# A convolution and expert layer on one core: the inverse transform taken in four token classes over 128 frequencies

## The chip, the cores and the metric

The kernel runs on one core of a Trainium2 chip. The core has five engines with a program of their own each: TensorE (PE in the profile, its weight loads PEld), VectorE (DVE), ScalarE (ACT), GpSimd (POOL) and SyncE (SP); they meet at semaphores alone. The metric is the device time of one launch in microseconds, the median of three runs.

## The reference, cut to what matters

Eight sequences ("batches") of 512 tokens with 256 channels go through two layers with a layer norm behind each. The first is a gated long convolution, the second a mixture of 16 experts, 4 to each token, with a shared expert beside them:

```python
u = x @ W_in + b_in                       # 256 -> 768
x0, x1, v = split(short_conv(u, 3 taps))
v = causal_fft_conv(v * x1, filter) + bias
x = layernorm(x + (v * x0) @ W_out + b_out)
probs = softmax(x @ gate_w.T); top 4 of 16, weights normalised
moe = sum of 4 experts: (silu(x @ w1.T) * (x @ w3.T)) @ w2.T
shared = (silu(x @ sw1.T) * (x @ sw3.T)) @ sw2.T
out = layernorm(x + moe + shared)
```

The long convolution is done by a transform along the 512 tokens, a product with the filter's transform (256 odd frequencies, a real and an imaginary part) and the inverse transform.

## The kernel before

**Stages.** The batch stage goes over the eight batches one after the other, in `body(i)` of each engine for i = 0 to 8; the last call only ends batch 7. While `body(i)` transforms batch i, it projects batch i+1 and routes batch i-1 to its experts. Each token's row is written four times, by indirect DMAs that POOL issues ("scatters", 16 a batch, 128 rows each), into a table in HBM sorted by expert. The tile stage then reads that table in tiles of 128 rows, runs each through its expert, and a last part sums the parts of each token. No instruction of the last two stages is changed.

**PE in `body(i)`.** In this order: `forward` (forward transform of batch i from `zt`, into four PSUM banks), `project_u(i+1)` (six pieces of 128 channels), `transpose_x1` (the normed batch i-1), the inverse transform (16 products of 128x128 weights with 256 columns, in two frequency halves f, two token classes s (even and odd tokens), two channel halves c and two parts, real and imaginary), `gates` and `shared_in` of batch i-1, `transpose_z(i+1)`, `project_out(i)`, `shared_out`, `ranks`. A float32 product of the program stands in the trace as two rows. The second half of `forward`'s last sums waits until DVE has read the ranks (`dve_slot`), whose PSUM bank it takes over; `project_u` waits for `xT_lo`, which POOL makes.

**DVE in `body(i)`.** `product(i, f)` for both halves: `fold_V` (L1380, L1381, sum and difference of the even and odd tokens' transforms), the complex product with `spec` (L1455 to L1461), and a butterfly (L1469, L1470) into `Y`, the two token classes. Then the short convolution of batch i+1 (`conv`, L1366), `make_z` (L1373), `yx` (L1490: result of the inverse, times x0), `logits`, `top` (the best four experts, `onehot` L1573), `gated`, `residual` (`r` L1628, statistics L1384, `mdiff` L1391 to `var` L1399), `add_shared`, `norm_scales`, `slots` (the rows' places; L1607 sums them, L1610 converts them to integers) and `end_rows`, whose last instruction L1644 on `dest` ends the body.

**POOL in `body(i)`.** Scatters 9 to 13 of batch i-2, a load of `xT_hi`, `add_bias` on `xtok` (L635, once `make_z` is done), scatters 14 to 16, the x0 taps of batch i+1 (`add_tap` L642 and `add_newest` L647, two channel halves; the last of the four waits for `var`), `rest_x` (`xT_lo`, L629, for the projection one body on; it waits for the third step of `slots`) and the first eight scatters of batch i-1, which wait for `end_rows` and for ACT's copies into the rows. `GROUPS` gives the split of the 16.

**ACT in `body(i)`** copies sums out of PSUM, evaluates the short convolution's first taps, the exponentials and gates, and fills the rows that are scattered (`fill_rows`, four copies).

The order is written out by hand on every engine. SP's loads of inputs stand off the steps that are spoken of here.

## Time and profile before

| | |
|---|---|
| three runs | 583.88, 586.5, 589.33 us, median 586.5 us |
| the profiled execution | 583.63 us, of which the span from first to last instruction is 581.8 us |
| busy in the span | PE 526.4, DVE 459.2, ACT 372.7, POOL 374.4 us |
| mean granted TensorE clock | 0.955 of full |
| 16 scatters of batches 0 to 6 | 112 instructions, 956 ns at the least, median 1020 ns, 1969 ns at the most |

The batch stage takes from the start to about 330 us, the tile stage the rest. "Busy" counts instructions of an engine; the waits of one engine for another, and the time that an instruction sits in the engine before it can read or write, are seen in the waits and in instructions that take longer than their like.

### The profile page before, as it was taken

To read this page: it belongs to the slowest core of one execution; us is meant where nothing else is said; L and a number is where in the kernel's file an instruction comes from. 1 tells how busy PE (TensorE), PEld (TensorE's weight loads), DVE (VectorE), ACT (ScalarE), POOL (GpSimd) and SP (SyncE) were. 2 spreads that over 40 slices of the span, in tenths; PEclk is the share of its full clock that TensorE was granted. 3 is DMA by queue.
4 is the path that set the end of the run, shared out by engine and by line. 5 is a ranking of instruction groups with operands and counts; after the bars stand their busy time and mean duration, and the time that the engine had idled before them with its cause. 6 is when DMAs were issued, how large, how long until landed. Compare 5 with 4: busy or idle time off the path is not lost.

```text
span 581.8 us, 11124 instructions
## 1 busy us (share of the span) xinstructions
PE 526.4 (90%) x3164; PEld 459.6 (79%) x3165; DVE 459.2 (79%) x1063; ACT 372.7 (64%) x769; POOL 374.4 (64%) x337
## 2 busy tenths in 40 slices
PE   5999999999999999999887399999999998999675
PEld 2788888877778778787665399999999897988643
DVE  5868897989989899897889875555555788887855
ACT  3737476838668386584609156777777766876653
POOL 0172224786877878778676877777676667677740
PEclk9999999999999999999796699999999989999967
DMA  7639221562533424322983966666568979999986
GB/s 235 221 78 392 74 73 61 201 196 93 151 101 128 127 82 145 108 90 84 328 288 94 295 214 190 202 202 196 182 190 252 337 260 350 303 310 361 347 311 199
DMA packets 72375, 117.10 MB, mean 201 GB/s; under 512 B 10006, under 2 KB 54103, under 8 KB 72026
## 3 DMA queue, kind: packets, MB, share of 16 engines
q1 hardware_dynamic: 43114, 62.38, 35.0%
q0 software_dynamic: 21136, 45.76, 22.9%
q10 hardware_dynamic: 8080, 8.41, 4.1%
q8 instruction: 22, 0.36, 0.3%
q14 instruction: 23, 0.19, 0.1%
HBM read 72.87 MB, written 47.87 MB: 208 GB/s over the span
## 4 chain that ended last, share of the span: by engine, by line
PE 60%; DVE 21%; DMA 9%; issue 4%; ACT 3%; SPq 1%; POOL 1%; POOLq 0%; ACTq 0%; DVEq 0%
PE bank L884 9%; PE bank L793 8%; PE bank L981 6%; PE bank L983 6%; PE bank L982 6%; DMA xt<-expert_rows 4%; PE bank L825 4%; PE bank L771 4%; PE bank L1031 4%; PE bank L941 4%; DMA token_parts<-ty,goes 3%; DVE slot L1610 2%; PE bank L1004 2%; DVE stats L1384 2%; PE bank L933 2%
## 5 line engine op out<-in xcount | busy, mean ns | idle before, releaser
L740 POOL DMA_INDIRECT token_parts<-ty,goes x144 | 143.7, 998 | 59.5 <-issue 31.1
L714 POOL DMA_INDIRECT expert_rows<-row,slot x112 | 128.3, 1145 | 46.1 <-issue 30.7
L981 PE MATMUL bank<-w_hi,xtT_hi 128*128 x288 | 87.9, 305 | 8.8 <-DVE xtT_lo L1713 8.8
L983 PE MATMUL bank<-w_hi,xtT_lo 128*128 x288 | 81.7, 284 | 0.0
L982 PE MATMUL bank<-w_lo,xtT_hi 128*128 x288 | 81.5, 283 | 0.0
L771 PE MATMUL bank<-zt,mats 128*128 128x256 f32 x256 | 58.4, 383 | 5.1 <-DVE slot L1610 5.1
L981 PEld LDWEIGHTS bank<-w_hi,xtT_hi 128*128 128x128 f32 x288 | 55.2, 192 | 9.1 <-issue 9.0
L1251 ACT ACTIVATE ty<-bank,xt 128x256 f32<-128x256 f32 x144 | 60.5, 473 | 0.1
L884 PE MATMUL bank<-mats,Y 128*128 128x256 f32 x256 | 58.9, 390 | 1.3 <-DVE Y L1470 1.3
L771 PEld LDWEIGHTS bank<-zt,mats 128*128 128x128 f32 x256 | 47.8, 190 | 13.2 <-DVE slot L1610 7.1
L1713 DVE TENSOR_TENSOR xtT_lo<-bank,xtT_hi 128x512 fp32r<-128x512 f32 x72 | 49.5, 688 | 11.0 <-ACT xtT_hi L1240 10.7
L884 PEld LDWEIGHTS bank<-mats,Y 128*128 128x128 f32 x256 | 49.6, 196 | 8.4 <-issue 1.4
L982 PEld LDWEIGHTS bank<-w_lo,xtT_hi 128*128 128x128 f32 x288 | 55.6, 193 | 0.1
L983 PEld LDWEIGHTS bank<-w_hi,xtT_lo 128*128 128x128 f32 x288 | 55.3, 192 | 0.0
L1698 DVE TENSOR_TENSOR taT_lo<-bank,taT_hi 128x256 fp32r<-128x256 f32 x72 | 30.2, 419 | 29.4 <-ACT taT_hi L1227 27.6
L981 PE MATMUL bank<-w_hi,taT_hi 128*128 x144 | 47.0, 327 | 5.5 <-DVE taT_lo L1698 5.5
L1233 ACT ACTIVATE tsl<-bank 128x256 f32<-128x256 f32 x72 | 28.0, 389 | 37.0 <-PE bank L983 36.5
L1240 ACT CAST xtT_hi<-bank 128x512 fp32r<-128x512 f32 x72 | 42.5, 591 | 9.1 <-PE bank L1031 6.4
L1031 PE MATMUL bank<-ident,xt 128*128 128x128 f32 x288 | 44.3, 275 | 2.8 <-DMA xt<-expert_rows 2.8
L1118 ACT ACTIVATE up<-bank,chan 128x512 f32<-128x512 f32 x48 | 33.1, 689 | 19.9 <-PE bank L793 16.5
L983 PE MATMUL bank<-w_hi,taT_lo 128*128 x144 | 40.9, 284 | 0.0
L982 PE MATMUL bank<-w_lo,taT_hi 128*128 x144 | 40.7, 283 | 0.0
(211 smaller groups left out, 1342.6 us busy)
## 6 DMA issues: line engine op xcount, KB each, us to landing
xt<-expert_rows SPq DMA_DIRECT2D x144, 129.0 KB, 3.0
row<-token_parts SPq DMA_DIRECT2D x21, 640.0 KB, 6.3
row_last<-token_parts SPq DMA_DIRECT2D x7, 640.0 KB
xT<-in_xT SPq DMA_DIRECT2D x8, 512.0 KB, 4.3
xtok<-in_x SPq DMA_DIRECT2D x8, 512.0 KB, 3.4
w_hi<-in_w POOLq DMA_DIRECT2D x1, 4096.0 KB, 17.0
w_lo<-in_w SPq DMA_DIRECT2D x4, 1024.0 KB, 12.1
xT_hi<-in_xT POOLq DMA_DIRECT2D x7, 512.0 KB, 4.6
```

The lines of the kernel that those rows point to most:

```text
L714: pool.indirect_dma_start(out=rows_d, out_offset=bass.IndirectOffsetOnAxis(ap=slot[q][:, n:n + 1], axis=0), in_=src[:, n // TOPK, n % TOPK ...
L740: pool.indirect_dma_start(out=parts_d, out_offset=bass.IndirectOffsetOnAxis(ap=goes[:, q_ * UNROLL + u:q_ * UNROLL + u + 1].bitcast(U32), ...
L771: mm = te_.matmul(ps[:, part * D:(part + 1) * D], fwd[:, 2 * s + t, part * NF * P + f * P:part * NF * P + (f + 1) * P], src[:, 2 * s + t, ...
L793: mm = te_.matmul(bank[n % 2][:, :], w[:, c, m * P:(m + 1) * P], x[:, c, :], start=(c == 0 and part == 0), stop=(c == DC - 1 and part == 2))
L884: mm = te_.matmul(bank[4 + c][:, s * 2 * P:(s + 1) * 2 * P], Y[:, f, s, part * D + c * P:part * D + (c + 1) * P], inv[:, part * NF + f, s ...
L981: te_.matmul(ps, x_hi, w_hi, start=first, stop=False)
L982: te_.matmul(ps, x_hi, w_lo, start=False, stop=False)
L983: return te_.matmul(ps, x_lo, w_hi, start=False, stop=last)
L1031: mm = te_.transpose(bank[j % 2][:, (a * DC + c) * P:(a * DC + c + 1) * P], xt[:, at, c * P:(c + 1) * P], ident[:, :])
L1240: sc.copy(xtT_hi[:, v % 2, :, :, :].rearrange("p a c t -> p (a c t)"), bank[v % 2][:, :]).then_inc(t_xhi, 1)
L1251: sc.activation(ty[:, u, :], bank[6 + v % 2][:, n * D:(n + 1) * D], ACT.Identity, scale=xt[:, q_ * UNROLL + u, D:D + 1]).then_inc(t_yc, 1)
L1713: ve.tensor_tensor(xtT_lo[:, v % 2, :, :, :].rearrange("p a c t -> p (a c t)"), bank[v % 2][:, :], xtT_hi[:, v % 2, :, :, :].rearrange("p ...
```

## The change

The inverse transform works on four token classes (token number modulo 4) and 128 frequencies in place of two classes and 256. To that end DVE does a second butterfly between the two frequency halves: f=1's sum and difference are written back into `prod`, and two more instructions of 128x1024 elements, a sum and a difference, make `Y`. On PE each of the 16 products has 128 columns in place of 256, and the frequency halves no longer add up in PSUM. The forward matrix has its second half of frequencies in reverse order, and the inverse matrix is a half as large.

On PE, `gates` (into bank 7) and `shared_in` now stand ahead of the inverse, and `transpose_x1` (into banks 4 and 5) between the fourth and the fifth piece of the projection. On DVE, `logits` stand ahead of `make_z`; the sum in `slots` writes integers itself, without a conversion, and `cuts` is written in four batches alone; the loop over batches is written out. On POOL, 15 scatters stand ahead of `add_bias` and one behind it, the last `add_newest` no longer waits for `var`, and `rest_x` waits for the end of `end_rows` in place of the third step of `slots`. On ACT, rows 3 and 4 are filled between the two copies of `copy_even`, the second of which comes before the norm's scaling, and x1's transposes are copied inside the short convolution.

```diff
-GROUPS = (range(8), range(8, 13), range(13, TT * TOPK))
+GROUPS = (range(8), range(8, 15), range(15, TT * TOPK))
...
@@ -88,9 +89,12 @@
-    ang = np.pi * np.outer(n, 2 * np.arange(L // 2) + 1) / (2 * L)
+    k = np.arange(P)
+    ang = np.pi * np.outer(n, 2 * np.concatenate([k, L // 2 - 1 - k]) + 1) / (2 * L)
     fwd = np.concatenate([np.cos(ang), -np.sin(ang)], 1)
-    inv = np.concatenate([np.cos(ang.T), -np.sin(ang.T)], 0) / L
+    out_at = np.arange(L).reshape(P, QUAD).T.reshape(-1)
+    ang = np.pi * np.outer(2 * k + 1, out_at) / (2 * L)
+    inv = np.concatenate([np.cos(ang), -np.sin(ang)], 0) / L
...
-            Y = ab_("Y", [P, NF, 2, 2 * D])
-            mats = ab_("mats", [P, TT + 2 * NF, L])
+            Y = ab_("Y", [P, 2, 2, 2 * D])
+            mats = ab_("mats", [P, TT + 2, L])
             fwd, inv = mats[:, 0:TT, :], mats[:, TT:, :]
...
+            if is_end(i):
+                return c
+            return 4 + c if has_this(i) else 6 + c
 
         def zT_bank(i):
...
@@ -681,13 +686,12 @@
                     add_tap(i + 1, 1 - q, 0)
                     add_newest(i + 1, 1 - q, 0)
                     add_tap(i + 1, 1 - q, 1)
-                    pool.wait_ge(ln_var, i + 1)
                     add_newest(i + 1, 1 - q, 1)
                 if two_next(i):
                     if is0(i):
                         pool.wait_ge(ln_nmr, 1)
                     else:
-                        pool.wait_ge(dve_slot, SLOT_N * (i - 1) + 3)
+                        pool.wait_ge(dve_row, 3 * i)
                     rest_x(i + 2)
                 if not is0(i):
 
...
                 if has_next(i):
-                    project_u(i + 1)
+                    project_u(i + 1, range(VC))
                 if not is0(i):
                     transpose_x1(i, q)
-                    if is_end(i):
-                        gates(i)
-                if has_this(i):
-
-                    after(pe_e, dve_r, 2 * i)
-                    for f in range(NF):
-                        pe_e.wait_ge(dve_Y, 2 * (NF * i + f + 1))
-                        for c in range(DC):
-                            for s in range(2):
-                                for part in range(2):
-                                    mm = te_.matmul(bank[4 + c][:, s * 2 * P:(s + 1) * 2 * P],
-                                                    Y[:, f, s, part * D + c * P:part * D + (c + 1) * P],
-                                                    inv[:, part * NF + f, s * 2 * P:(s + 1) * 2 * P],
-                                                    start=(f + s + part == 0), stop=(f == NF - 1 and s + part == 2))
-                            if f == NF - 1:
-                                mm.then_inc(pe_y, 1)
-                if is_end(i):
-                    ranks(i, 6)
-                    project_out(i)
-                    shared_in(i)
-                elif not has_this(i):
+                if has_next(i):
+                    project_u(i + 1, range(VC, UC))
+                if not has_this(i):
                     gates(i, 4)
                     shared_out(i - 1)
                     shared_in(i)
                     ranks(i, 5)
                 elif not is0(i):
-                    gates(i)
+                    gates(i, 0 if is_end(i) else 7)
                     shared_in(i)
+                if has_this(i):
+                    inverse(i)
+                if is_end(i):
+                    ranks(i, 6)
...
+
+
+                after(pe_e, dve_r, 2 * i)
+                for at, r in enumerate((3, 0, 1, 2)):
+                    if at < 2:
+                        pe_e.wait_ge(dve_Y, YN * (i + 1) - 1 + at)
+                    for c in range(DC):
+                        for part in range(2):
+                            kind = (part, 1, 1 - part, 0)[r]
+                            mm = te_.matmul(bank[4 + c][:, r * P:(r + 1) * P],
+                                            Y[:, kind, r % 2, part * D + c * P:part * D + (c + 1) * P],
+                                            inv[:, part, r * P:(r + 1) * P], start=(part == 0), stop=(part == 1))
+                        if at == QUAD - 1:
+                            mm.then_inc(pe_y, 1)
+
             def transpose_x1(i, q):
 
                 pe_e.wait_ge(act_x1, TT * i)
                 if is_end(i):
...
@@ -926,8 +933,7 @@
 
                 pe_e.wait_ge(act_x1T, 2 * i)
                 if has_next(i):
-                    pe_e.wait_ge(act_u, UC * (i + 2))
-                    after(pe_e, dve_acc, 2 * (i - 1))
+                    pe_e.wait_ge(act_even, NF * (i + 1))
                 for t in range(TT):
                     for c in range(DC):
                         mm = te_.matmul(bank[to][:, t * E:(t + 1) * E], x1T[:, c, t * P:(t + 1) * P],
@@ -936,6 +942,8 @@
 
             def shared_in(i):
 
+                if has_this(i):
+                    pe_e.wait_ge(dve_V, 2 * NF * i + 2)
                 for n in range(2):
                     for c in range(DC):
...
                 pe_e.wait_ge(dve_lg, 2 * i)
+                if has_next(i):
+                    pe_e.wait_ge(act_u, UC * (i + 2))
+                    after(pe_e, dve_acc, 2 * (i - 1))
                 for t in range(TT):
                     mm = te_.matmul(bank[to + t // 2][:, (t % 2) * D:(t % 2 + 1) * D], aT[:, t * P:(t + 1) * P],
...
                     if n:
                         first_tap(n - 1)
+                    if between and n == VC - 1:
+                        between()
                     if is0(i) and n in (0, 3):
                         net_sin(n // 3)
                 first_tap(UC - 1)
 
             def x0_taps(i):
 
-                after(act, dve_Y, 2 * NF * i)
+                after(act, dve_Y, YN * i)
                 for n in range(VC, UC):
                     sc.activation(prodA[:, n - VC, :], up[n][:, 1:L + 1], ACT.Identity, scale=tap(1, ORDER[n])).then_inc(act_tap, 1)
...
@@ -1160,6 +1179,9 @@
             def body(i, q, h):
                 if has_this(i):
                     copy_even(i, 0, pe_fwd, act_even)
+                    if not (is0(i) or is1(i)):
+                        fill_rows(i - 2, q, range(2, TT))
+                    copy_even(i, 1, pe_fwd, act_even)
                 if not is0(i):
 
                     act.wait_ge(ln_nmr, i)
@@ -1169,16 +1191,12 @@
                                       scale=rstd[:, t:t + 1]).then_inc(act_x1, 1)
                 if not has_this(i):
                     fill_rows(i - 2, q, range(2))
-                if has_this(i):
-                    copy_even(i, 1, pe_fwd, act_even)
                 if has_this(i) and not (is0(i) or is1(i)):
                     store_acc(i - 2, q)
                 if has_next(i):
-                    short_conv(i + 1, 1 - q)
-                if not is0(i):
-                    for c in range(DC):
...
                     sc.activation(sd[:, :], var[:, :], ACT.Sqrt).then_inc(ln_sd, 1)
                 if not is0(i) and has_next(i):
-                    fill_rows(i - 1, 1 - q)
+                    fill_rows(i - 1, 1 - q, range(2))
...
+                if f == 0:
+                    to0, to1 = (split(Y[:, 1, :, :])[:, s, :, :] for s in range(2))
+                else:
+                    to0, to1 = prod[:, :, 0, D:], prod[:, ::-1, 1, D:]
+                ve.tensor_tensor(to0, at0, at1, ALU.add).then_inc(dve_Y, 1)
+                ve.tensor_tensor(to1, at0, at1, ALU.subtract).then_inc(dve_Y, 1)
+                if f:
+                    near, far = split(Y[:, 1, :, :]), prod[:, :, :, D:].rearrange("p h s d -> p s h d")
+                    dve.wait_ge(dve_Y, YN * i + 4)
+                    ve.tensor_tensor(split(Y[:, 0, :, :]), near, far, ALU.add).then_inc(dve_Y, 1)
+                    dve.wait_ge(dve_Y, YN * i + 5)
+                    ve.tensor_tensor(near, near, far, ALU.subtract).then_inc(dve_Y, 1)
 
             def body(i, q, h):
                 if has_this(i):
...
@@ -1478,6 +1505,8 @@
                 if has_next(i):
                     for n in range(0, VC, 2):
                         conv(i + 1, n)
+                    if not is0(i):
+                        logits(i, 7)
                     make_z(i + 1)
                 if is_end(i):
                     top(i)
...
-                                 axis=AXX, op=ALU.add).then_inc(dve_slot, 1)
-                dve.wait_ge(dve_slot, n0 + 4)
-                ve.tensor_copy(slot[1 - q][:, :], slot_f[:, :]).then_inc(dve_slot, 1)
-                late = i - CUTS[-2] if isinstance(i, int) else -1
-                if q == 1 and late < 0:
-                    ve.tensor_copy(cuts[:, 0:2, :], cuts[:, 2:3, :].broadcast_to([P, 2, E])).then_inc(cut_made, 1)
-                    dve.wait_ge(cut_made, 2 * h + 1)
-                    dve.wait_ge(dve_slot, n0 + 2)
-                    ve.tensor_copy(cuts[:, 2:, :], base[:, :].unsqueeze(1).broadcast_to([P, NCLASS - 2, E])).then_inc(cut_made, 1)
-                if 0 <= late < 2:
-                    dve.wait_ge(cut_made, CUTS[-3] + 1 + late)
-                    ve.tensor_copy(cuts[:, 3 + late:, :], base[:, :].unsqueeze(1).broadcast_to([P, NCLASS - 3 - late, E])
-                                   ).then_inc(cut_made, 1)
+                ve.tensor_reduce(out=slot[1 - q][:, :], in_=onehot[:, :, :, :].rearrange("p t k e -> p (t k) e"),
+                                 axis=AXX, op=ALU.max).then_inc(dve_slot, 1)
+                if i in CUTS:
+                    n = CUTS.index(i)
+                    at = n + 1 if n else 0
+                    after(dve, cut_made, n)
+                    ve.tensor_copy(cuts[:, at:, :], base[:, :].unsqueeze(1).broadcast_to([P, NCLASS - at, E])).then_inc(cut_made, 1)
 
             def residual(i):
 
```

**DVE**, from the second butterfly step of `product(i, 1)` to `top`, before:

```order
L1455 TENSOR_TENSOR prod<-V,spec 128x1024
L1456 TENSOR_TENSOR prod<-V,spec 128x1024
L1459 TENSOR_TENSOR prod<-prod 128x2x256
L1461 TENSOR_TENSOR prod<-prod 128x2x256
L1469 TENSOR_TENSOR Y<-prod 128x512
L1470 TENSOR_TENSOR Y<-prod 128x512
L1366 SCALAR_TENSOR_TENSOR vc<-up,chan,vc 128x512 x4
L1366 SCALAR_TENSOR_TENSOR x1c<-up,chan,x1c 128x512 x4
L1373 TENSOR_TENSOR vc<-vc,x1c 128x512 x2
L1490 SCALAR_TENSOR_TENSOR yx<-bank,chan,x_0 128x512 x2
L1555 TENSOR_REDUCE lmax<-bank 128x4
L1557 TENSOR_TENSOR lg<-bank,lmax 128x64
```

and now:

```order
L1490 TENSOR_TENSOR prod<-prod 128x2x256
L1491 TENSOR_TENSOR prod<-prod 128x2x256
L1495 TENSOR_TENSOR Y<-Y,prod 128x1024
L1497 TENSOR_TENSOR Y<-Y,prod 128x1024
L1384 SCALAR_TENSOR_TENSOR vc<-up,chan,vc 128x512 x4
L1384 SCALAR_TENSOR_TENSOR x1c<-up,chan,x1c 128x512 x4
L1583 TENSOR_REDUCE lmax<-bank 128x4
L1585 TENSOR_TENSOR lg<-bank,lmax 128x64
L1391 TENSOR_TENSOR vc<-vc,x1c 128x512 x2
L1519 SCALAR_TENSOR_TENSOR yx<-bank,chan,x_0 128x512 x2
L1594 MAX m<-ex 128x8 x4
```

L1490 and L1491 are now the first butterfly, into `prod`, L1495 and L1497 the second one; `logits` (L1583, L1585) have moved ahead of `make_z` (L1391), and `top` (L1594) follows `yx` (L1519) at once.

**PE**, from the transposes of x1 to `project_out`, before:

```order
L921 MATMUL bank<-ident,x_0 128x128 x8
L128 REGISTER_ALU
L880 ISA
L884 MATMUL bank<-mats,Y 128x256 x8
L880 ISA
L884 MATMUL bank<-mats,Y 128x256 x8
L929 ISA
L933 MATMUL bank<-gate,x1T 128x16 x8
L941 MATMUL bank<-x1T,sw 128x512 x4
L808 REGISTER_ALU
L815 MATMUL bank<-ident,vc 128x128 x8
L825 MATMUL bank<-w_out,yx 128x256 x8
```

and now, from `gates` on (the transposes and the last two pieces of the projection stand ahead):

```order
L939 MATMUL bank<-gate,x1T 128x16 x8
L946 REGISTER_ALU
L949 MATMUL bank<-x1T,sw 128x512 x4
L907 REGISTER_ALU
L911 MATMUL bank<-mats,Y 128x128 x16
L812 ISA
L132 REGISTER_ALU
L819 MATMUL bank<-ident,vc 128x128 x8
L829 MATMUL bank<-w_out,yx 128x256 x8
L958 REGISTER_ALU
L961 MATMUL bank<-sw,aT 128x256 x4
```

The inverse (L884, now L911) has moved behind `gates` and `shared_in` (L939, L949) and stands directly ahead of `transpose_z` (L819); it is as many products, of 128 columns each.

**POOL**, from the ninth scatter of a batch to the first of the next, with the semaphores waited for, before:

```order
L714 DMA expert_rows<-row,slot 69632x258 [waits pe_x1T]
L714 DMA expert_rows<-row,slot 69632x258 x4
L623 DMA xT_hi<-in_xT 128x2x512 [waits pe_u]
L635 TENSOR_TENSOR xtok<-xtok,bout 128x1024 [waits ld_xtok,dve_z]
L714 DMA expert_rows<-row,slot 69632x258 x3
L642 TENSOR_TENSOR x_1<-x_1,prod 128x512 [waits act_tap]
L647 TENSOR_TENSOR x_1<-x_1,up 128x512 [waits pool_conv]
L642 TENSOR_TENSOR x_1<-x_1,prod 128x512 [waits act_tap]
L647 TENSOR_TENSOR x_1<-x_1,up 128x512 [waits pool_conv,ln_var]
L629 TENSOR_TENSOR xT_lo<-xT,xT_hi 128x1024 [waits ld_xhi,ld_xT,dve_slot]
L714 DMA expert_rows<-row,slot 69632x258 [waits act_row,dve_slot,dve_row]
```

and now:

```order
L718 DMA expert_rows<-row,slot 69632x258 [waits pe_x1T]
L718 DMA expert_rows<-row,slot 69632x258 x6
L628 DMA xT_hi<-in_xT 128x2x512 [waits pe_u]
L640 TENSOR_TENSOR xtok<-xtok,bout 128x1024 [waits ld_xtok,dve_z]
L718 DMA expert_rows<-row,slot 69632x258
L647 TENSOR_TENSOR x_1<-x_1,prod 128x512 [waits act_tap]
L652 TENSOR_TENSOR x_1<-x_1,up 128x512 [waits pool_conv]
L647 TENSOR_TENSOR x_1<-x_1,prod 128x512 [waits act_tap]
L652 TENSOR_TENSOR x_1<-x_1,up 128x512 [waits pool_conv]
L634 TENSOR_TENSOR xT_lo<-xT,xT_hi 128x1024 [waits ld_xhi,ld_xT,dve_row]
L718 DMA expert_rows<-row,slot 69632x258 [waits act_row,dve_slot,dve_row]
```

Two scatters have moved from behind `xtok` (`add_bias`) to ahead of it, the last `up` step has lost its wait for `ln_var`, and `xT_lo` (`rest_x`) waits for `dve_row`, the end of DVE's body.

## Rows read from the trace of the kernel before

**Rows 1.** DVE timeline of a batch: start us, us, engine, line, op, out<-in, count.
```profile
167.20 0.16 DVE L1399 SCALAR_TENSOR_TENSOR var<-mdiff,var 128x4 f32<-128x4 f32 x1
...
170.02 1.98 DVE L1610 CAST slot<-slot_f 128x16 uint32<-128x16 f32 x1
...
172.52 0.18 DVE L1644 TENSOR_SCALAR dest<-dest 128x16 int32<-128x16 int32 x1
...
175.09 1.22 DVE L1456 TENSOR_TENSOR prod<-V,spec 128x1024 f32<-128x1024 f32 x1
...
191.33 1.41 DVE L1490 SCALAR_TENSOR_TENSOR yx<-bank,chan,x 128x512 f32<-128x512 f32 x2
...
194.90 0.78 DVE L1573 TENSOR_TENSOR onehot<-eidx,i 128x256 f32<-128x256 f32 x1
...
201.85 0.98 DVE L1391 TENSOR_TENSOR mdiff<-stats 128x4 f32<-128x4 f32 x1
```

**Rows 2.** POOL timeline, from the same batch into the next.
```profile
169.61 2.36 POOL L629 TENSOR_TENSOR xT_lo<-xT,xT_hi 128x1024 fp32r<-128x1024 f32 x1 [1.07 <-DVE onehot L1604]
173.50 0.98 POOL L714 DMA_INDIRECT expert_rows<-row,slot  x1 [1.54 <-DVE dest L1644]
...
190.69 1.56 POOL L714 DMA_INDIRECT expert_rows<-row,slot  x1 [0.31 <-issue]
...
193.01 2.38 POOL L635 TENSOR_TENSOR xtok<-xtok,bout 128x1024 f32<-128x1024 f32 x1
...
199.14 1.28 POOL L642 TENSOR_TENSOR x<-x,prod 128x512 f32<-128x512 f32 x1
...
201.54 1.27 POOL L642 TENSOR_TENSOR x<-x,prod 128x512 f32<-128x512 f32 x1
203.46 1.09 POOL L647 TENSOR_TENSOR x<-x,up 128x512 f32<-128x512 f32 x1 [0.65 <-DVE var L1399]
```

**Rows 3.** DVE timeline, end of the norm statistics of batch 1.
```profile
95.36 0.16 DVE L1399 SCALAR_TENSOR_TENSOR var<-mdiff,var 128x4 f32<-128x4 f32 x1
```

**Rows 4.** DVE timeline, the same step of batch 6.
```profile
274.33 0.16 DVE L1399 SCALAR_TENSOR_TENSOR var<-mdiff,var 128x4 f32<-128x4 f32 x1
```

**Rows 5.** Waits in 91 to 270 us: who waited for whom, total us, times, longest.
```profile
DVE r L1628 <- PE bank L825: 12.5, 11, 1.5
...
POOL x L647 <- DVE var L1399: 8.1, 5, 5.5
...
PE bank L771 <- DVE slot L1610: 5.1, 5, 1.3
```

**Rows 6.** PE timeline, same batch.
```profile
182.95 7.07 PE L884 MATMUL bank<-mats,Y 128*128 128x256 f32 x32
189.86 1.85 PE L933 MATMUL bank<-gate,x1T 128*128 128x16 f32 x16
```

**Rows 7.** DVE timeline, start of batch 1.
```profile
63.48 0.70 DVE L1406 SCALAR_TENSOR_TENSOR nmr<-msum,rstd 128x4 f32<-128x4 f32 x1
...
65.41 2.29 DVE L1455 TENSOR_TENSOR prod<-V,spec 128x1024 f32<-128x1024 f32 x1
```

**Rows 8.** POOL timeline, batch 7 and after.
```profile
297.20 1.00 POOL L714 DMA_INDIRECT expert_rows<-row,slot  x1 [0.30 <-issue]
298.22 2.36 POOL L635 TENSOR_TENSOR xtok<-xtok,bout 128x1024 f32<-128x1024 f32 x1
...
326.03 1.97 POOL L714 DMA_INDIRECT expert_rows<-row,slot  x1 [0.30 <-issue]
```

**Rows 9.** DVE timeline, batch 7 and after.
```profile
300.67 1.29 DVE L1628 TENSOR_TENSOR r<-bank,xtok 128x512 f32<-128x512 f32 x2
...
325.95 4.62 DVE L1548 TENSOR_TENSOR w_lo<-w_lo,w_hi 128x1024 fp32r<-128x1024 f32 x4
```

**Rows 10.** Windows: stretch, length, busy us of PE, PEld, DVE, ACT, POOL, granted clock, DMA.
```profile
281.00:284.20 3.20, 2.45 (x20) 2.22 (x21) 3.20 (x5) 2.80 (x4) 2.90 (x2) 1.00 0.96 299
284.20:291.00 6.80, 5.47 (x17) 4.46 (x17) 6.73 (x12) 1.54 (x2) 5.28 (x6) 0.50 1.08 381
```

42 lines of the change are left out of this document (22 added, 20 removed).

## The prediction

> **What bounds the kernel now.** I read the waits first, then the timelines of DVE and POOL over one batch, then TensorE's. The batch stage is the only one that the change touches. There the end of the norm statistics (`var`) of batch 1 starts at 95.36 and that of batch 6 at 274.33 us [rows 3, 4]: five periods in 178.97 us, 35.8 us each. TensorE looks full, but in every period it waits 1.0 us (5.1 us in 5 times) for DVE's `slots`, and DVE waits 12.5 us in 11 times, some 2.5 a period, for `project_out` [rows 5]. No engine alone sets the 35.8.
>
> What closes the loop is POOL with DVE. In the timelines [rows 1, 2] the reader is to see pairs of ends: the conversion L1610 takes 1.98 us and ends at 172.00, when POOL's `xT_lo` (169.61 + 2.36) ends at 171.97; `mdiff` takes 0.98 us and ends at 202.83, when the third x0 tap (201.54 + 1.27) ends at 202.81; `onehot` takes 0.78 us across the end of `add_bias` (193.01 + 2.38 = 195.39). Their like take 0.16 to 0.4 us. So a DVE instruction of this kind stands still until POOL's tensor step is over. POOL's own chain, from the end of `dest` (172.52 + 0.18 = 172.70): first scatter after 0.8 us; 12 starts of 1.43 us to the 13th at 190.69; that one and the load of `xT_hi` to 193.01; `add_bias` to 195.39; three scatters to 199.14; three tap steps to 202.81. That is 30.1 us after `dest`. Then `mdiff` ends, `var` 0.5 us later, and the next `dest` 5.3 us behind `var` (167.36 to 172.70). 30.1 + 0.5 + 5.3 = 35.9: the period.
>
> **The change, part by part.**
>
> *Inverse on TensorE.* 32 rows take 182.95 to 189.86, 6.91 us or 0.216 each [rows 6]. A row of 128 columns is not cheaper than a half of that, 0.108, and not dearer than a row of `gates`, whose 16 columns leave the weight load as its cost: 1.85 us for 16, 0.116. I take 0.112, as the two ends are near: 3.6 us, 3.3 less. TensorE could do a period in 35.8 - 1.0 - 3.3 = 31.5 us. Since it does not close the loop, this buys waits, not time: it will be idle between the end of the inverse and `make_z`. It also waits for `xT_lo`, which now ends 2.4 us behind `dest`, before the projection; with 4 us of slack that costs nothing.
>
> *Second butterfly.* Two instructions of 1024 elements, each as L1456: 1.22 us [rows 1], 2.5 us with the step between dependent ones. They stand ahead of `conv`, so `make_z`, `yx` and all behind are later by that on DVE.
>
> *DVE alone.* Of the 35.8 us, 2.5 are waits for `project_out`; 1.8 is the stall of L1610, 0.8 that of `mdiff`, 0.4 that of `onehot`: 30.3 remain. The butterfly adds 2.5. `xT_lo` now starts at the end of `dest` and so meets L1455 instead of the conversion; batch 1 has that meeting already: L1455 takes 2.29 us there [rows 7] for about 1.22, so 1.1. That is 33.9 us, below the loop. The earlier `logits`, `gates` and `shared_in` fill waits that DVE no longer has.
>
> *The loop.* Ahead of it: `xT_lo` (0.08 + 2.36) now lies between `dest` and the first scatter, which comes 0.2 to 0.8 us behind it in place of 0.8 behind `dest`: +1.8 to +2.4. Two scatters moved from one side of `add_bias` to the other: nothing to +0.3 (1.25 each behind, 1.43 ahead). The butterfly beside the scatters: next to DVE's subtractions of the same size a scatter takes 1.97 us for 1.0 [rows 8, 9]; two such instructions hold one scatter or none: 0 to +1.0, I take +0.2, as next to L1455 and L1456 the mean start was 1.43 and not 2.27. Behind it: without conversion and stall, and without the copies of `cuts` in most batches, `dest` ends some 3.1 us after `var` and not 5.3: -2.2. The last tap step no longer waits for `var`; that frees POOL, which then waits for `dest` anyway: 0. Sum -0.4 to +1.5, taken as +0.2: 36.0 us. Five periods: **+1.0**.
>
> *Batches 0 and 1*, where no scatter runs. In batch 0 `yx`, `project_out` and the residual follow DVE: +2.5. L1406, stalled to 0.70 us by the tap that waited for `var` [rows 7], falls back to 0.16: -0.5. In batch 1 the butterfly (+2.5) takes the place of two waits for `project_out` (some 2.3 by the mean of rows 5); `onehot` may now meet a tap step of 1.27 us, at a distance of 0.1 us in my layout: -0.5 to +0.6. I take **+1.7** at batch 1's `var`, bounds +0.8 and +2.6.
>
> *Batch 7.* Its residual starts at 300.67, as `add_bias` ends (298.22 + 2.36 = 300.58) [rows 8, 9]. Now two more scatters stand ahead of `add_bias`; they follow each other there by 1.27 us: +2.5. ACT's second pair of row copies, behind one more copy, +0.5; the shorter way to `dest`, -0.1. DVE works nearly without a pause from there to the tile stage, so it is carried to the end: **+2.9**. At the least 0, if `project_out` had come later anyway and the scatters run faster.
>
> Sum +1.7 + 1.0 + 2.9 = +5.6 us against the profiled execution's 583.6 us: 589.2. That execution lies 2.9 us below the median 586.5, so the median is forecast at **592.1 us**, 0.95% above. A difference under 1% (580.6 to 592.4) cannot be told from no change: the three runs of the kernel before lie 5.4 us apart. The forecast's own range is 588 to 598.
>
> **The rivals.**
>
> *DVE sets the period* (faster). It decides if the scatters start 2.1 us sooner in sum, as with 14 starts at the 1.27 us of batch 7 in place of 1.43; then `add_bias` and the taps are over before `onehot` and `mdiff`, and 33.9 us stand. 5 x (33.9 - 35.8) = -9.5; with +1.7 and +2.9 it is -4.9, 581.6 us; with nothing lost at the end, 577. For it: POOL's own work is the same. Against: DVE's two-input steps, which stretch the scatters, get more.
>
> *The last tap step slips in* (slower). `mdiff` is followed by three more small steps up to `var`. Before, the last `add_newest` (1.09 us, [rows 2]) waited for `var` and could not come between. Now it may start once the third tap has ended, and hold the rest of them up: up to +1.1 a period, five times, 597.6 us. It decides from the point where DVE reaches `mdiff` before the third tap ends, which in my layout is the case by 0.6 us. No row shows who goes first. The Trainium skill (SBUF — State Buffer, the section on SBUF's two separate sides) says that VectorE's instructions with two SBUF inputs and GpSimd's share a port pair as an exclusive lock, held by whichever starts first for the whole instruction; the stalls above agree in ending with POOL's step. By that rule the step would hold `var` up for its full length.
>
> *The clock falls* (slower). In 281.0 to 284.2 us TensorE was busy for 2.45 of 3.2 us, in transposes and `gates`, and from 284.2 on the granted clock is 0.50, the lower of its two levels, for 6.8 us [rows 10]. Between inverse and `project_out` there will be 3.9 us with but 1 us of transposes. At half clock `project_out` takes 3.5 us more; of that DVE, which has `top` to do, sees 1 to 2 us: 597 to 602 us. Against it: waits of 1 to 1.3 us left the clock at 1.00 before.
>
> *It does not do what it says.* If the stall of L1610 came with writing integers, the sum that now writes them would keep it: +1.8 a period, 601 us. The common end with `xT_lo` speaks against.
>
> **How the numbers follow.** Forecast 0.40, two thirds of it within 1%, the rest above (0.27 and 0.13). DVE sets the period 0.28: 0.19 faster by over 1%, 0.09 within. Last tap step 0.10, clock 0.09, integers 0.03: slower. Left over 0.10, mostly a gain whose place I do not see (0.06 faster, 0.04 within). Sums: faster 0.25, within 1% 0.40, slower 0.35. The range of 8 in 10 goes from 575, a little under the DVE case without loss at the end, to 601.
>
> **What would show it.** Right: the inverse's 32 rows take 3.5 to 3.8 us; from `var` to `var` 35.8 to 36.6 us; `mdiff` and `onehot` still end with POOL's steps; L1455 takes 2.2 us or so in each batch; batch 7's residual starts as `add_bias` ends, later than before. TensorE has gaps of 2 us and more ahead of `transpose_z`. Wrong: a period near 34 us with `mdiff` at 0.16 us (DVE sets it), starts of scatters under 1.35 us in the mean, small steps behind `mdiff` of 1 us (the tap slipped in), or a granted clock of 0.50 between 62 and 270 us.

## The result and the profile after

The changed kernel takes 595.98 us (median of ten runs, 593.2 to 598.23), the kernel before 584.17 us beside it (ten runs, 579.97 to 589.33): a ratio of **1.0206, 95% interval 1.0172 to 1.0240**, slower by 12 us. The forecast was 592.0 us, 575 to 601; the time lies in the range, above the forecast by 4 us and above the bound of 1%. The profiled execution took 596.44 us with a span of 594.6 us, 12.8 us above the span of before.

The page of the changed kernel; busy us, share of the span and count of each engine:

```profile
span 594.6 us, 11114 instructions
PE 519.6 (87%) x3164; PEld 452.4 (76%) x3165; DVE 484.1 (81%) x1067; ACT 373.4 (63%) x769; POOL 376.9 (63%) x337
```

PE has lost 6.8 us and DVE has gained 24.9; POOL, which by the experiments below closes the loop, has gained 2.5. The inverse did become shorter, and what follows it waits. PE's timeline in a steady batch (start us, us, engine, line, op, out<-in):

```profile
157.68 3.73 PE L911 MATMUL bank<-mats,Y 128*128 128x128 f32 x32
163.41 1.73 PE L819 MATMUL bank<-ident,vc 128*128 128x128 f32 x8 [2.01 <-DVE vc L1391]
```

3.73 us for 7.07 [rows 6], and then 2.0 us of waiting for `make_z`. DVE's timeline of the same batch:

```profile
165.84 2.98 DVE L1601 TENSOR_TENSOR onehot<-eidx,i 128x256 f32<-128x256 f32 x1
...
172.71 0.72 DVE L1409 TENSOR_TENSOR mdiff<-stats 128x4 f32<-128x4 f32 x1
...
173.62 1.02 DVE L1415 TENSOR_SCALAR var<-var 128x4 f32<-128x4 f32 x1
174.68 0.17 DVE L1417 SCALAR_TENSOR_TENSOR var<-mdiff,var 128x4 f32<-128x4 f32 x1
...
177.04 0.42 DVE L1635 TENSOR_REDUCE slot<-onehot 128x16 uint32<-128x256 f32 x1
...
177.79 0.17 DVE L1665 TENSOR_SCALAR dest<-dest 128x16 int32<-128x16 int32 x1
```

And POOL's, up to the scatters of the next batch:

```profile
166.15 2.38 POOL L640 TENSOR_TENSOR xtok<-xtok,bout 128x1024 f32<-128x1024 f32 x1
...
172.15 1.27 POOL L647 TENSOR_TENSOR x<-x,prod 128x512 f32<-128x512 f32 x1
173.49 1.12 POOL L652 TENSOR_TENSOR x<-x,up 128x512 f32<-128x512 f32 x1
178.04 2.37 POOL L634 TENSOR_TENSOR xT_lo<-xT,xT_hi 128x1024 fp32r<-128x1024 f32 x1 [3.42 <-DVE dest L1665]
180.56 1.79 POOL L718 DMA_INDIRECT expert_rows<-row,slot  x1
...
191.76 1.56 POOL L718 DMA_INDIRECT expert_rows<-row,slot  x1 [0.30 <-issue]
```

The reader is to set these beside [rows 1] and [rows 2]. The third tap ends at 173.42 and `mdiff` with it, as before. But then the last `add_newest` runs, from 173.49 to 174.61, and the small step L1415, 0.17 us of work, takes 1.02 us and ends at 174.64. After `dest` come 0.08 us, `xT_lo`, 0.15 us and then the first scatter, 2.60 us behind the end of `dest` where it was 0.80.

`var` of batches 1 and 6 (DVE timeline), against 95.36 and 274.33 [rows 3, 4]:

```profile
100.17 0.16 DVE L1417 SCALAR_TENSOR_TENSOR var<-mdiff,var 128x4 f32<-128x4 f32 x1
...
285.79 0.16 DVE L1417 SCALAR_TENSOR_TENSOR var<-mdiff,var 128x4 f32<-128x4 f32 x1
```

185.6 us for 179.0: five periods of 37.1 in place of 35.8 us (four of 37.2 to 37.3, and the last, into batch 6, 36.5). So of the 12.8 us, 4.8 are there at batch 1's `var`, 6.7 come in the five periods, 2.7 in batch 7, and 1.4 are given back behind it. That last part, from batch 7's `var` to the end, lies between 275.2 and 283.6 us over the traces shown here, so the 1.4 us is no gain of the change.

### The profile page after: what moved, and what is told of

It reads as the page before. It is cut to its first block and busy times, and to the rows that moved or that the text cites. A ratio compares the mean times of both kernels' runs of the same rounds, so it can differ in the third digit from the quotient of the medians.

```text
span 594.6 us, 11114 instructions
## 1 busy us (share of the span) xinstructions
PE 519.6 (87%) x3164; PEld 452.4 (76%) x3165; DVE 484.1 (81%) x1067; ACT 373.4 (63%) x769; POOL 376.9 (63%) x337
## 3 DMA queue, kind: packets, MB, share of 16 engines
q1 hardware_dynamic: 42858, 61.86, 33.9%
q0 software_dynamic: 21136, 45.76, 22.2%
## 5 line engine op out<-in xcount | busy, mean ns | idle before, releaser
L718 POOL DMA_INDIRECT expert_rows<-row,slot x112 | 131.2, 1171 | 44.3 <-issue 31.7
L1720 DVE TENSOR_TENSOR taT_lo<-bank,taT_hi 128x256 fp32r<-128x256 f32 x72 | 30.2, 419 | 30.4 <-ACT taT_hi L1245 29.6
L1251 ACT ACTIVATE tsl<-bank 128x256 f32<-128x256 f32 x72 | 28.0, 389 | 34.5 <-PE bank L994 34.4
L1220 ACT ACTIVATE sd<-var 128x4 f32<-128x4 f32 x8 | 1.6, 205 | 68.4 <-DVE var L1417 68.4
L797 PE MATMUL bank<-xT_hi,w_in_hi 128*128 128x512 f32 x94 | 38.7, 412 | 4.1 <-POOL xT_lo L634 4.1
```

Source lines behind the costliest of these rows:

```text
L718: pool.indirect_dma_start(out=rows_d, out_offset=bass.IndirectOffsetOnAxis(ap=slot[q][:, n:n + 1], axis=0), in_=src[:, n // TOPK, n % TOPK ...
L797: mm = te_.matmul(bank[n % 2][:, :], w[:, c, m * P:(m + 1) * P], x[:, c, :], start=(c == 0 and part == 0), stop=(c == DC - 1 and part == 2))
```

## The experiments

Three theories were set against each other. **Theory 1**: POOL's chain with DVE's stalls closes the loop, and the last tap step that slips in between `mdiff` and `var` is the largest part of the loss. **Theory 2**: the granted clock, which now falls in nearly every batch. **Theory 3**: DVE's added work, the second butterfly. All times of whole kernels are medians; the ratios are against the kernel before, run on the same chip in the same session. Periods are read from one trace each.

### The wait put back: a_lnvar

```diff
                     add_tap(i + 1, 1 - q, 1)
+                    pool.wait_ge(ln_var, i + 1)
                     add_newest(i + 1, 1 - q, 1)
```

> The changed kernel with one wait put back: POOL's last add_newest waits for var again, as in the kernel before. Theory 1 (POOL's chain closes the loop and the last tap step slips in between mdiff and var): the small step L1415 falls from 1.02 us to about 0.2, var to var from 37.3 to about 36.4 us, and POOL, which has 3.4 us of waiting for dest, loses nothing; some six periods, -5 us, about 591. Theory 2 (the fallen clock makes the loss) and theory 3 (the second butterfly on DVE makes it): 595 to 597, and the period stays 37.3.

593.11 us, ratio 1.0167 (1.0091 to 1.0243). DVE's timeline (lines are one higher):

```profile
171.36 0.73 DVE L1410 TENSOR_TENSOR mdiff<-stats 128x4 f32<-128x4 f32 x1
...
172.27 0.17 DVE L1416 TENSOR_SCALAR var<-var 128x4 f32<-128x4 f32 x1
172.48 0.16 DVE L1418 SCALAR_TENSOR_TENSOR var<-mdiff,var 128x4 f32<-128x4 f32 x1
```

and POOL's:

```profile
172.72 1.09 POOL L652 TENSOR_TENSOR x<-x,up 128x512 f32<-128x512 f32 x1 [0.65 <-DVE var L1418]
175.84 2.37 POOL L634 TENSOR_TENSOR xT_lo<-xT,xT_hi 128x1024 fp32r<-128x1024 f32 x1 [2.02 <-DVE dest L1666]
```

The step is back at 0.17 us and the period at 36.4: 0.85 us a period, as theory 1 says, and POOL still waits 2.0 us for `dest`. The five periods give 4.2 us in the trace, of the 5 that were expected. The median falls by 2.9 only, and the interval of the ratio overlaps that of the changed kernel: that the gain is real is read from the small step and from the periods, which agree with one another, and not from the whole time. In this trace batches 1 and 7 and the part behind them are 0.4, 0.6 and 0.8 us longer and the start 0.9 us shorter. A wait had been taken away that cost nothing and kept an instruction out of a bad place.

### The clock: a_fill and a_fill9

```diff
                 if has_this(i):
                     inverse(i)
+                    fill(18)
...
+            def fill(n, to=6):
+
+                for _ in range(n):
+                    te_.matmul(bank[to][:, 0:P], fwd[:, 0, 0:P], inv[:, 0, 0:P], start=True, stop=True)
```

(9 in a_fill9, and in each as many into bank 4 ahead of the inverse of batch 0).

> The changed kernel with 18 more matmuls of 128 columns, whose result nobody reads, between the inverse and transpose_z in every batch, and 18 ahead of the inverse in batch 0, so that TensorE has no 2 us gap there. Theory 2 (clock): the stretches of 3.4 us at a granted clock of 0.50 between 51 and 277 us are gone; var of batches 0 and 1 come 1.5 to 2 us sooner each (-3 to -4 us, about 592), and if the steady batches lose by it too, another -1 a period (586). Theory 1: the clock counts in batches 0 and 1 alone, the period stays 37.3 us. Theory 3: no change, 596.

> As a_fill with half as much filling: there one matmul showed as two rows, so that the 18 took 4.2 us, twice the gap, and held transpose_z and project_out up by as much as the full clock gave back. 9 matmuls (18 rows, 2.1 us) now fill the gap and no more. Theory 2 (clock): the stretches at 0.50 between 51 and 277 us are gone, project_out takes 3.6 us, the first residual of batch 0 comes at 61.5 us instead of 62.8, that of batch 1 1 to 2 us sooner against batch 0's var; -2 to -4 us in all, 592 to 594, the steady period stays 37.3 since r does not wait for project_out there. Theory 1 alone: 596.

a_fill: 599.7 us, 1.0272 (1.0195 to 1.0350). a_fill9: 598.25 us, 1.0268 (1.0206 to 1.0329). Both lie above what any of the theories had put down. Windows of the steady batches (stretch, length, busy us of PE, PEld, DVE, ACT, POOL, granted clock, DMA), first of the changed kernel:

```profile
104.00:286.00 182.00, 165.93 (x835) 134.63 (x834) 178.85 (x351) 118.46 (x176) 144.19 (x114) 0.95 0.37 122
163.90:167.30 3.40, 3.40 (x13) 2.95 (x12) 3.33 (x17) 2.83 (x4) 3.09 (x4) 0.50 0.33 94
```

then of a_fill9:

```profile
104.00:286.00 182.00, 169.04 (x926) 138.81 (x925) 179.07 (x350) 118.33 (x176) 144.48 (x114) 1.00 0.37 122
```

The stretches at 0.50 are gone from the steady batches, the granted clock is 1.00 there, and the period is 37.2 to 37.3 us as before the filling. In the steady batches the clock costs nothing: `r` starts as soon as DVE has done the step ahead of it. Theory 2 is out for the 6.7 us. For batch 0 the two kernels settle nothing: a_fill held `transpose_z` up for longer than the gap was, and in a_fill9, whose start was 1.0 us later, 1.55 us of gap stayed open and `project_out` ran at 0.58 again. Neither says anything of batch 7, where the clock falls behind a gap that lies ahead of the transposes, and not where the filling stands.

### DVE's part and POOL's part: a_nobfly and a_nobias

```diff
 # a_nobfly
-                    ve.tensor_tensor(split(Y[:, 0, :, :]), near, far, ALU.add).then_inc(dve_Y, 1)
...
-                    ve.tensor_tensor(near, near, far, ALU.subtract).then_inc(dve_Y, 1)
 # a_nobias
-                nc.gpsimd.tensor_tensor(out=xtok[:, :, :], in0=xtok[:, :, :],
-                                        in1=bout[:, :].unsqueeze(1).broadcast_to([P, TT, D]),
-                                        op=ALU.add).then_inc(pool_xb, 1)
+                pool.sem_inc(pool_xb, 1)
```

> The changed kernel without its second butterfly: L1495 and L1497 are left out and the inverse multiplies the first butterfly's results, so that DVE has 2.5 us less a batch and the output is not the transform's. Theory 3 (DVE's added work makes the loss): -2.5 us in each of eight batches, about 577. Theory 1: DVE gets to mdiff 2.5 us sooner, ahead of the third tap's end, so that var is out before the tap steps; then POOL's own chain from xT_lo to the last add_newest (34.0 us behind dest) or DVE's remaining stalls close the loop: a period of 34 to 36 us, 578 to 588. Batches 0 and 1: -2.5 each in theory 3, -1 to -2.5 in theory 1.

> The changed kernel without POOL's add_bias (2.4 us; b_out is not added, the wait for xtok's load stays). Theory 1 (POOL's chain closes the loop): scatters and taps behind it come 2.4 us sooner, onehot falls from 2.98 to about 0.4 us, mdiff still ends with the third tap, period 37.3 to 34.9 or 35.5, -11 to -14 us: 582 to 585; batch 7's residual starts sooner by some 1 to 2.4 us. Theory 3 (DVE's own work sets the period): DVE gains only what onehot's stall cost, 2.6 us at most, and mdiff no longer ends with a tap. Theory 2 (clock): 596.

a_nobfly: 586.74 us, 1.0062 (1.0026 to 1.0098). `var` of batch 0 comes 2.3 us sooner and of batch 1 5.7 us sooner than in the changed kernel: 2.3 and another 3.4 us, for a butterfly of 2.5 us in each. But the five periods are 35.9, 36.4, 36.6, 37.4 and 35.0 us: shorter by 0.9 in the mean for 2.5 us of DVE work taken away. DVE's timeline in batch 3, and then in batch 5:

```profile
164.45 0.83 DVE L1409 TENSOR_TENSOR mdiff<-stats 128x4 f32<-128x4 f32 x1
...
165.28 1.23 DVE L1411 TENSOR_TENSOR var<-stats 128x4 f32<-128x4 f32 x1
...
238.76 0.74 DVE L1409 TENSOR_TENSOR mdiff<-stats 128x4 f32<-128x4 f32 x1
...
239.69 1.02 DVE L1415 TENSOR_SCALAR var<-var 128x4 f32<-128x4 f32 x1
```

In batch 5 the same step is held by the last tap. In batches 2, 3, 4 and 6 DVE comes sooner, and for nothing: `mdiff` ends with the second tap step, the sum L1411 with the third (166.50 and 166.48 us in batch 3). Theory 3 fails for the loop and holds for the two batches without scatters.

a_nobias: 583.37 us, 0.9976 (0.9928 to 1.0024). 2.4 us of POOL taken away give 1.9 a period in the mean (35.0 to 35.5). `onehot` takes 0.39 us for 2.98:

```profile
198.20 0.39 DVE L1599 TENSOR_TENSOR onehot<-eidx,i 128x256 f32<-128x256 f32 x1
...
200.48 0.69 DVE L1647 TENSOR_TENSOR r<-bank,xtok 128x512 f32<-128x512 f32 x1 [0.67 <-PE bank L827]
202.10 0.69 DVE L1647 TENSOR_TENSOR r<-bank,xtok 128x512 f32<-128x512 f32 x1 [0.94 <-PE bank L827]
```

Two engines with about as much to shed, 2.4 and 2.5 us, and a return of 1.9 from the one and 0.9 from the other: POOL closes the loop, as theory 1 has it. One thing could spoil the comparison: a_nobias takes `onehot`'s stall of 2.6 us off DVE as well. But that stall is gone in a_groups below too (0.39 to 0.40 us), where POOL has as much to do as in the changed kernel, and the five periods there are 36.9 us in the mean for 37.1. And what is late next is `project_out` again, on which DVE now waits.

### The scatters moved: a_groups

```diff
-GROUPS = (range(8), range(8, 15), range(15, TT * TOPK))
+GROUPS = (range(8), range(8, 13), range(13, TT * TOPK))
```

> The changed kernel with GROUPS as in the kernel before (8, 5 and 3 scatters in place of 8, 7 and 1). Theory 1 with the prediction's step for batch 7: two scatters fewer stand ahead of add_bias of batch 7, which ends some 2.5 us sooner, at about 312.3 us of the trace; its residual then waits for project_out and starts 2.0 to 2.4 us sooner; the steady period stays at 37.0 to 37.3 us; about -2.2 us, 593.7. Rival (the scatters ahead of add_bias cost in every batch, since DVE's two-input work stretches them there): -0.2 to -0.3 a period as well, 592.

596.18 us, 1.0198 (1.0144 to 1.0252): no gain that can be told from the changed kernel, for an expected 2.2 us. Its periods are 37.2 to 37.9 us and one of 34.8. DVE in batch 7, first of the changed kernel:

```profile
314.87 1.29 DVE L1649 TENSOR_TENSOR r<-bank,xtok 128x512 f32<-128x512 f32 x2 [3.09 <-POOL xtok L640]
```

then of a_groups:

```profile
310.74 0.68 DVE L1649 TENSOR_TENSOR r<-bank,xtok 128x512 f32<-128x512 f32 x1
312.14 0.69 DVE L1649 TENSOR_TENSOR r<-bank,xtok 128x512 f32<-128x512 f32 x1 [0.72 <-PE bank L829]
```

`add_bias` did end sooner (310.0, with a batch 6 that was 2.8 us sooner, so 2.0 us net), but the second half of `r` then waits for `project_out`, and from batch 6's `var` to batch 7's it is 31.85 us for 32.39. Taking the moved scatters back gives 0.5 us in batch 7, not 2.5. (The traced execution lies 4 us above the median, all of it behind batch 7's `var`, which comes 3.3 us sooner than in the changed kernel.)

### A shorter way from `var` to the scatters: a_comb and b_int_gate

```diff
 # a_comb: the wait of a_lnvar, and in both:
+                    row_gates(i - 1)               # the product of the gates, first step of end_rows
                     slots(i, q, h, 6)
-                    end_rows(i - 1)
+                    end_rows(i - 1, False)
 # a_comb, POOL
-                        pool.wait_ge(dve_row, 3 * i)
+                        pool.wait_ge(dve_slot, SLOT_N * (i - 1) + 3)
                     rest_x(i + 2)
 # b_int_gate: the kernel before, sum without conversion
-                ve.tensor_reduce(out=slot_f[:, :], ..., op=ALU.add)
-                ve.tensor_copy(slot[1 - q][:, :], slot_f[:, :])
+                ve.tensor_reduce(out=slot[1 - q][:, :], ..., op=ALU.max)
```

> The changed kernel with three edits: the last add_newest waits for var again; xT_lo starts behind the third step of slots, as in the kernel before, and not behind dest; the multiplication of the gates into the rows (two SBUF inputs) stands ahead of slots and not behind, where xT_lo would hold it up. Theory 1 (the chain dest, xT_lo, scatters, add_bias, scatters, taps, var, slots is the loop): 36.4 us of a_lnvar less the part of xT_lo that now lies beside the sum and the dest steps, 0.9 to 1.7: a period of 34.7 to 35.5 us, about 582 to 587. Rival (DVE's own work sets the period once the POOL chain is short): 33.9 of the prediction's sum plus onehot's larger stall of 2.0, so 35.9 or more, 589 and up.

> The kernel before with two edits, one of them a part of the change: the sum over the experts writes the integer slots itself (no conversion), and the multiplication of the gates stands ahead of slots. No second butterfly, no new inverse. Theory 1: sum and dest no longer wait for xT_lo, and the first scatter starts as xT_lo ends (2.5 us behind the third step of slots) and not 1.5 us later: period 35.9 to 34.5 or 35.1 us, 575 to 579. Rival (TensorE closes the loop at 35.8 less its waits for slots): the waits for slots shrink by as much and 34.8 us stand. Theory 3 (DVE): -1.8 a period, the stall, 571.

The reduction takes the maximum in place of the sum, as the changed kernel does; of each 16 numbers that it goes over, all but one are 0, so the result is the same.

Both missed: a_comb 590.73 us, 1.0171 (1.0108 to 1.0234), a period of 36.0 for an expected 34.7 to 35.5; b_int_gate 582.07 us, 0.9995 (0.9970 to 1.0021), periods of 35.6 to 35.9 for an expected 34.5 to 35.1. DVE of b_int_gate:

```profile
205.01 0.42 DVE L1608 TENSOR_REDUCE slot<-onehot 128x16 uint32<-128x256 f32 x1
205.35 2.11 DVE L1645 COPY row<-dest 128x16 int32<-128x16 int32 x1
```

POOL of the same kernel:

```profile
205.06 2.36 POOL L629 TENSOR_TENSOR xT_lo<-xT,xT_hi 128x1024 fp32r<-128x1024 f32 x1 [1.16 <-DVE onehot L1605]
208.47 0.98 POOL L714 DMA_INDIRECT expert_rows<-row,slot  x1 [1.05 <-DVE dest L1648]
```

The sum runs beside `xT_lo` without a stall; the copy of 16 numbers behind it takes over the whole stall of the conversion, and ends with `xT_lo`. In batches that write `cuts`, that copy takes 2.1 us instead. In a_comb the same copy takes 2.11 us and ends 0.04 us behind `xT_lo`. The expected gain turned into a new wait one instruction on.

### Versions that avoid it: b_rows, b_rows_bias, a_rows_bias, a_comb_bias

```diff
 # b_rows: the kernel before, integer sum, and
+                    end_rows(i - 1)
                     slots(i, q, h, 6)
-                    end_rows(i - 1)
 # b_rows_bias, a_rows_bias also: POOL's add_bias left out, in residual (DVE)
+                ve.tensor_tensor(xtok[:, :, :], xtok[:, :, :], bout[:, :].unsqueeze(1).broadcast_to([P, TT, D]),
+                                 ALU.add).then_inc(pool_xb, 1)
 # a_rows_bias: in the changed kernel, with GROUPS of a_groups and the waits of a_comb
 # a_comb_bias: in a_comb, b_out on PE in project_out
+                    mm = te_.matmul(bank[4 + t // 2][:, (t % 2) * D:(t % 2 + 1) * D], ones[0:1, :], bout[0:1, :],
+                                    start=False, stop=True)
```

> The kernel before with the sum writing integers itself and all three steps of end_rows (gates, row numbers, dest) ahead of slots. b_int_gate had shown that the next copy between SBUF tiles (the row numbers, or cuts) takes over the conversion's stall of 2.1 us. Theory 1 with that: POOL now waits for nothing that stands behind xT_lo's start but the sum of 0.42 us; xT_lo starts 0.35 us later, the first scatter 0.15 us behind its end and not 0.8 behind dest; period 35.7 to 35.1 us, -0.5 a period, about 578 to 580. Rival (TensorE closes this loop): 35.7 stays, 582.

> As b_rows, with the addition of b_out moved from POOL to DVE (1.22 us ahead of the residual, where DVE waits for project_out). Theory 1: POOL's chain is 2.4 us shorter, onehot's stall is gone; then TensorE's own 34.8 us (35.8 less its 1.0 us of waits) close the loop: period 34.8 to 35.1, batch 7 sooner by 1 to 2 us; 574 to 578. Rival (POOL is not what closes the loop, DVE is): DVE has 1.2 us more and loses 0.4 of a stall, so +0.8 a period, 587.

> The changed kernel with the same edits: the last add_newest waits for var, GROUPS 8, 5 and 3, end_rows ahead of slots and xT_lo behind the third step of slots, b_out added on DVE. What the two inverse transforms are worth when POOL's chain is short: TensorE alone takes 31.5 us here against 34.8 in b_rows_bias, DVE alone 33.9 less the stall in L1455 plus 1.2, some 34.2 us. Theory 1: period 34.2 to 35.0; batches 0 and 1 keep their +3 to +4 us (butterfly twice, one clock stretch), so 576 to 582, not below b_rows_bias. Rival (TensorE's saving pays once POOL is out of the way): period under 34 us and a time below b_rows_bias.

> As a_comb, and the addition of b_out is taken from POOL to TensorE: project_out gets one more matmul with a contraction of 1 for each token tile (ones by b_out), 8 rows of 256 columns, 1 to 2 us. Theory 1: POOL's chain is 2.4 us shorter and onehot's stall is gone; a_nobias fell by 2.0 a period, so 33 to 33.9 us, where DVE's own 31 to 32 us or TensorE's 31.5 + 1.5 come next: 570 to 578 us. Rival (the added matmuls lengthen the way from yx to r in batches 0, 1 and 7, and TensorE closes the loop): 34 us and more, 580.

b_rows: 581.3 us, 0.9986 (0.9948 to 1.0024), periods of 35.3 and 35.8 by turns: the first scatter starts 0.16 us behind `xT_lo`, but the gain of 0.3 a period, for an expected 0.5, is too small for its time to be told from before.

b_rows_bias: **576.96 us, 0.9869 (0.9814 to 0.9925)**, faster than both kernels. a_rows_bias: 589.26 us, 1.0102 (1.0040 to 1.0164), above the expected 576 to 582. Windows from batch 1's `var` to batch 5's, of b_rows_bias:

```profile
95.50:236.00 140.50, 139.87 (x681) 115.24 (x680) 132.78 (x289) 97.11 (x144) 109.47 (x88) 1.00 0.42 136
```

and of a_rows_bias:

```profile
100.20:241.80 141.60, 130.81 (x685) 107.71 (x684) 138.70 (x295) 97.33 (x144) 108.17 (x88) 0.99 0.42 135
```

With POOL's chain shortened, PE is busy for 139.87 of 140.5 us in b_rows_bias: 35.1 us a period, and by its busy time TensorE closes the loop. There the shorter inverse ought to pay; in a_rows_bias PE has indeed 9 us less, but DVE is busy for 138.70 of 141.6 us. The butterfly has moved the bound, not lowered it: four periods of 35.1 us against 35.4 (one of them 36.4 in a_rows_bias), with the late start of batches 0 and 1 on top (batch 1's `var` comes at 100.0 us for 95.3). Of the 12.3 us between the two medians the two traces show 8.0: that of a_rows_bias is the fastest of its four executions, and what the others lose no trace shows.

a_comb_bias failed: 629.16 us (612 to 634, and the trace is of the slowest). PE's timeline of `project_out`:

```profile
225.39 1.22 PE L823 MATMUL bank<-bout,ones 1*128 1x256 f32 x2
226.54 2.08 PE L820 MATMUL bank<-w_out,yx 128*128 128x256 f32 x4
```

and the window around it:

```profile
222.00:240.00 18.00, 17.86 (x46) 10.83 (x46) 9.89 (x34) 4.34 (x7) 7.21 (x7) 0.53 0.26 76
```

The eight added rows take 2.8 us even at full clock (0.69 for two, from 105.11 us of the same timeline), and in every other batch of this trace the granted clock is low, 0.53 in this window of 18 us; there the period is 43.6 us, and 38.0 in the others. Why it falls there the runs don't say.

## Why the prediction was right or wrong

**In the sum.**

| term | forecast | measured in the trace |
|---|---|---|
| `var` of batch 1 | +1.7 | +4.8 |
| five periods | +1.0 | +6.7 |
| batch 7 | +2.9 | +2.7 |
| behind it | 0 | -1.4 |
| sum | +5.6 | +12.8 |

The base was off as well: the median of three runs of before, 586.5 us, became 584.17 with ten, so the forecast in the form of a ratio (592.1 / 586.5 = 1.0095) stands further from 1.0206 than 592 from 596. It was +5.6 us forecast and +12 measured; that 596 lies near 592 and inside a range of 575 to 601 owes something to luck with the base and to the width of the range.

**What bounds the kernel: right.** POOL's chain with DVE's stalls closed the loop before and after. For the changed kernel a_nobias against a_nobfly shows it; for the kernel before, b_rows_bias against b_rows, where 2.4 us off POOL and 1.2 more on DVE make the kernel faster, if by 0.4 a period only, as TensorE stands close behind. The inverse takes 3.73 us (forecast 3.5 to 3.8) and buys waits, as said. Behind the wait of 2.0 us the granted clock stands at its lower level for 3.4 us in nearly every steady batch, and that cost nothing there (a_fill9).

**The loop: its largest step failed.** "The last tap step no longer waits for `var`; that frees POOL, which then waits for `dest` anyway: 0" should have been +0.85: the step slipped in, as the second rival had it at 10%. That rival's own condition, DVE at `mdiff` before the third tap ends, was put at 0.6 us in the forecast's own layout and so was met by the forecast itself: it should have carried most of the chance. The rule drawn on for it (the Trainium skill, SBUF — State Buffer, the section on SBUF's two separate sides: whichever starts first holds the pair for the whole instruction) agrees in that the held step ends 0.03 us behind the tap. But not every step was held up: the tap starts at 173.49 us, and the two-input steps that start at 173.43 (L1411) and 173.51 (L1413) took their 0.15 us; it hit the `tensor_scalar` L1415 behind them.

The other terms of a period, from the ends of `var` and `dest` in both traces: `var` to `dest` 5.0 to 3.0 us (-2.0; forecast -2.2, from a batch that writes `cuts`); `dest` to the first scatter 0.8 to 2.6 (+1.8, the lower end); from there to the third tap's end 29.4 to 30.2 (+0.8; forecast +0.2 for moved scatters and butterfly, bounds 0 and 1.3); third tap to `var` 0.56 to 1.42 (+0.86; forecast 0). Sum about +1.45, and 35.8 + 1.45 = 37.25. The +0.86 was put at 0; the scatters' term was taken too near its lower end: the one beside L1495 and L1497 takes 1.56 us in each steady batch (0.96 in its place in a_nobfly), the first one, beside L1473 and L1474, 1.8, and 0.96 where DVE reads PSUM. Of the 30.2 us, 29.5 to 29.7 are left without the butterfly (a_nobfly) and 30.0 to 30.2 with the scatters moved back (a_groups): the butterfly makes about 0.5 of the +0.8, the two moved scatters next to nothing.

**Batches 0 and 1: mis-sized.** Of the +4.8 us, 0.8 is a later start of this execution (the first `fold_V` at 37.0 for 36.2 us; over the traces shown here it lies between 35.8 and 39.2). `make_z` of batch 0 is 2.5 us later behind it, the butterfly as forecast. Then the first `r` starts 4.5 us behind `make_z` and not 3.5: transposes and `project_out` run at half clock from 58.0 to 61.4 us, which the rival of the clock had named, though for the loop. Its price is read from the trace alone; no run took it away there by itself. Batch 1 adds 0.5, inside its bounds.

**Batch 7: the size right by luck, the cause in part.** The forecast put +2.5 on the two scatters ahead of `add_bias`. a_groups took them back and found 0.5. The cover was named ("if `project_out` had come later anyway"), and it was there: `yx` ends 24.6 us behind `var` of batch 6 and not 22.2. `add_bias` and `project_out` are both late, and taking away one of them gives little. What makes `yx` late is the butterfly in part alone. Without it (a_nobfly) batch 7 is as long, 32.4 us, and `yx` still ends 23.5 us behind `var`. In the changed kernel DVE waits 2.4 us for `gates`, whose rows on PE are these:

```profile
292.96 1.42 PE L928 MATMUL bank<-ident,x 128*128 128x128 f32 x8 [2.14 <-ACT x L1190]
295.05 3.60 PE L939 MATMUL bank<-gate,x1T 128*128 128x16 f32 x16 [0.68 <-ACT x1T L1112]
```

PE stood idle for 2.14 us ahead of the transposes, and from 296 to 302 us the granted clock is 0.50. In a_rows_bias, with the butterfly, the idle time there is 1.43 us, `gates` take 1.96 us at a clock of 1.00, and `yx` ends 22.7 us behind `var`. So the clock that the forecast feared for the loop seems to have a share in batch 7; as a_rows_bias differs in other edits too, how large it is no run shows.

**DVE alone: too low as a period.** 33.9 us was the forecast; in a_nobias, without `onehot`'s stall, DVE is busy for 100.0 of 105.8 us, 33.3 a period, but the period is 35.0 to 35.5, with waits for `project_out` that the sum had left out as no longer there. The rival of the faster kernel would then have given about 35.2 and no gain of 9.5 us. (Its 577 us "with nothing lost at the end" leaves out the +1.7 of batches 0 and 1 as well; with them it is 578.7.)

**The integer sum: right**, L1635 takes 0.42 us, and the rival of 601 us is out. **L1473** takes 2.27 to 2.29 us, as forecast. `onehot` takes 2.98 in steady batches: as before it ends 0.3 us behind `add_bias`, but it begins 0.3 us ahead of it and waits for all of it. It costs the loop next to nothing while POOL closes it (a_groups).

The stall was taken for one of instructions with two SBUF inputs, and the conversion counted among them. The kernels show it wider: copies (2.11 us for 16 numbers) and the `tensor_scalar` (1.02) stand still, the sum over `onehot` (0.42) does not. This agrees with the Trainium skill, SBUF — State Buffer, section "Who interferes with whom", which counts copies, casts and `tensor_scalar` among what can take the shared pair, beside instructions with two SBUF inputs, and has reductions never contend.

## What to carry to other kernels

Before a wait is removed because its engine "waits anyway", look at what the freed instruction can run into: here an unneeded-looking wait kept a 1.1 us POOL step out of a row of 0.15 us DVE steps on the critical path, and its removal cost 0.85 us in each period. Price an edit on the engine that closes the loop: 2.4 us off POOL gave 1.9 a period, 2.5 us off DVE 0.9, and TensorE's 3.3 us bought gaps. Where two causes cover each other, as in batch 7, undoing one measures neither. And a gap of TensorE that costs nothing in the steady batches may cost in the first (1.0 us by its trace) and the last, where other waits end last.
